# Cross-attention and a binarized FFN on 8 cores: wider first loads, constants moved ahead, FFN products in plain f32, residual as two f32r parts

**Profiler page.** How to read it: one execution, slowest core, us unless ns; L and a number is a source line. 1 busy time by engine, 2 the same in 40 slices (tenths; PEclk the granted TensorE clock), 3 DMA queues, 4 the chain that set the end, 5 groups by cost and what they waited for, 6 DMA issues and landing times.

```text
span 52.0 us, 1096 instructions; the slowest of 8 cores (48.7 to 52.0 us)
## 1 busy us (share of the span) xinstructions
PE 44.4 (85%) x422; PEld 34.4 (66%) x422; DVE 27.7 (53%) x74; ACT 22.9 (44%) x42; POOL 23.2 (45%) x51
## 2 busy tenths in 40 slices
PE   1999629488999897999999999979989999999800
PEld 1434024173996576985869778858968999999600
DVE  3814026571299979799920503303796096967420
ACT  0640002403000689990829981029229578971000
POOL 5910505888688293069268960000797005050000
PEclk9999999999999999999999999999997559999999
DMA  0399778999984000000000000000000000000023
GB/s 0 44 308 194 186 183 248 336 325 366 323 321 170 17 0 0 13 0 0 0 0 6 13 0 0 0 0 0 13 6 0 0 0 0 0 0 0 0 100 102
DMA packets 2165, 4.25 MB, mean 82 GB/s; under 512 B 240, under 2 KB 1776, under 8 KB 1904
## 3 DMA queue, kind: packets, MB, share of 16 engines
q1 hardware_dynamic: 1872, 3.93, 24.5%
q10 hardware_dynamic: 288, 0.26, 2.5%
HBM read 3.93 MB, written 0.26 MB: 81 GB/s over the span
## 4 chain that ended last, share of the span: by engine, by line
PE 57%; DVE 11%; POOL 11%; issue 8%; DMA 7%; ACT 1%; POOLq 0%; DVEq 0%
PE bank L584 12%; PE bank L708 11%; PE bank L553 7%; DMA x_in<-x 7%; PE bank L723 6%; PE bank L572 6%; PE bank L538 4%; DVE part_max L431 4%; POOL rstd L239 3%; PE bank L613 3%; PE bank L669 2%; POOL v_ones L286 2%; DVE stats L401 2%; DVE y L527 2%; PE bank L694 1%
## 5 line engine op out<-in xcount | busy, mean ns | idle before, releaser
L431 DVE TRANSPOSE_TENSOR_REDUCE part_max<-bank 128x16 f32<-128x512 f32 (+2 forms) x12 | 6.2, 564 | 1.5 <-PE bank L560 1.5
L584 PE MATMUL bank<-v_ones,probs 128*64 128x68 f32 (+1 forms) x176 | 6.6, 229 | 0.0
L553 PEld LDWEIGHTS bank<-q_t,k_diag 64*128 64x128 f32 x80 | 5.6, 187 | 1.2 <-ACT q_t L351 0.7
L340 ACT ACTIVATE probs<-bank 128x512 f32<-128x512 f32 (+2 forms) x12 | 5.1, 500 | 2.7 <-PE bank L572 2.7
L584 PEld LDWEIGHTS bank<-v_ones,probs 128*64 128x64 f32 (+1 forms) x176 | 5.4, 127 | 1.3 <-issue 0.6
L553 PE MATMUL bank<-q_t,k_diag 64*128 64x160 f32 (+4 forms) x80 | 5.8, 279 | 0.5 <-issue 0.3
L534 PE MATMUL bank<-ones 128*128 128x512 f32 x6 | 5.0, 992 | 1.1 <-DVE ones L471 1.1
L351 ACT ACTIVATE k_t<-bank,second 128x320 f32<-128x320 f32 x2 | 1.1, 528 | 10.7 <-PE bank L538 10.7
L388 ACT ACTIVATE hid<-bank,second,alpha 128x256 f32<-128x256 f32 x8 | 4.3, 563 | 1.5 <-PE bank L708 1.5
L252 POOL COPY v_ones<-v_t 32x320 f32<-32x320 f32 x8 | 3.6, 446 | 2.3 <-DVE v_t L425 2.1
L345 ACT ACTIVATE sign<-w 128x1024 fp32r<-128x1024 f32 x4 | 4.3, 1063 | 0.0
(11 more groups left out here) (88 smaller groups left out, 89.0 us busy)
## 6 DMA issues: line engine op xcount, KB each, us to landing
w<-w_t SPq DMA_DIRECT2D x2, 1024.0 KB, 11.1
first<-ctx_wk SPq DMA_DIRECT2D x2, 224.0 KB, 4.8
x_in<-x ACTq DMA_DIRECT2D x2, 128.0 KB, 5.0
wv<-wv_t SPq DMA_DIRECT2D x2, 128.0 KB, 6.6
wo<-wo_t SPq DMA_DIRECT2D x1, 256.0 KB, 12.3
y_out<-y SPq DMA_DIRECT2D x2, 128.0 KB, 1.8
second<-wq_tables SPq DMA_DIRECT2D x1, 186.0 KB, 6.2
wk<-wk_t SPq DMA_DIRECT2D x1, 128.0 KB, 6.5
```

The costliest lines, as they stand in the source:

```text
L340: act.activation(probs[:, u, 2 * NQ * n + a:2 * NQ * n + b], score_bank(u, n)[:, a:b], ACT.Exp, scale=SCALE).then_inc(probs_ready, 1)
L431: own.mark(dve.tensor_reduce(top[:, (2 * NQ * n + a) // KB:(2 * NQ * n + b) // KB], score_bank(u, n)[:, a:b].rearrange("p (a b) -> p a b", ...
L553: pe.matmul(score_bank(u, n)[:, at + KB * i0:at + KB * i1], k_diag[rows, m, j, :], q_t[rows, m, KB * i0:KB * i1], start=(k == 0), stop=Fal ...
L584: return pe.matmul(to[q0 % P:q0 % P + width, at + ROW * side:at + ROW * (side + 1)], probs[:, u, slot + q0:slot + q0 + width], v_ones[:, u ...
```

**Old kernel.**

| what | value |
|---|---|
| time, median of 3 | 53.86 us (53.7 to 54.21) |
| the profiled execution: its own time | 54.0 us |
| the profiled execution: span of its slowest core (core 4) | 52.0 us |
| spans of the 8 cores | 48.7 to 52.0 us |
| mean granted TensorE clock, cores 0, 5, 7 | 1.000 |
| mean granted TensorE clock, the other five | 0.966 to 0.967 |
| busy, core 4: PE, DVE, ACT, POOL | 44.4, 27.7, 22.9, 23.2 us |
| chain that ended last, core 4: share of PE | 57% |

**Reference program.**

```python
x = x + attention(layernorm(x), ctx, ctx)       # 16 heads of 16, keys within 64 of the query
x = x + ffn(layernorm(x))                       # D = 256, H = 1024
# ffn: weights replaced by alpha * sign(w), alpha = mean(|w|) of each output row
h   = gelu(einsum('bsd,hd->bsh', x, alpha1 * sign(w1)) + b1)
out = einsum('bsh,dh->bsd', h, alpha2 * sign(w2)) + b2
```

**Modification.** x is loaded as one transfer ahead of the others on the sync queue, instead of two on ScalarE's; the first key/weight pack becomes one transfer; the first half of the value weights joins the second pack, and the other three half-matrices of weights are one transfer. GpSimd builds quad_ones and key16 before the first inverse square roots, and clears the second half of v_ones and sets its ones after its first masked keys. The projection of values is issued in two halves around the scores, and half of the heads of values 1 are placed by VectorE. The maxima of units 2 and 3 are taken one unit after the other. The residual is split into two f32r parts, multiplied with an f32r identity. The FFN takes n2_t and hid as they are, in plain f32 matmuls, with sign weights stored as f32. The sums for alpha1 are 256 columns wide instead of one.

```diff
 @block.sync
-            for c in range(C):
-                sp.dma_start(first[:, c, :], ctx_wk[:, c, :]).then_inc(first_loaded[c], 16)
+            sp.dma_start(x_in[:, :, :], x).then_inc(x_loaded, 16)
+            sp.dma_start(first[:, :, :], ctx_wk).then_inc(first_loaded, 16)
             sp.dma_start(second[:, :], wq_tables).then_inc(second_loaded, 16)
-            sp.dma_start(wv[:, 0, :, :], wv_t[:, 0, :, :]).then_inc(wv_loaded[0], 16)
-            sp.dma_start(wk1[:, :, :], wk_t).then_inc(wk1_loaded, 16)
-            sp.dma_start(wq1[:, :, :], wq_t).then_inc(wq1_loaded, 16)
-            sp.dma_start(wv[:, 1, :, :], wv_t[:, 1, :, :]).then_inc(wv_loaded[1], 16)
+            sp.dma_start(rest[:, :, :, :], w_rest).then_inc(rest_loaded, 16)
...
 @block.gpsimd
-            pool.memset(v_ones[:, 2:UNITS, :, :], 0.0).then_inc(v_zeroed_pool, 1)
-            own.wait()
-            rstds(stats1_ready, rstd1_ready, mv1, rstd1)
...
+            i.then_inc(keys_made, 1)
             for p in range(HU):
                 r = slice(KB * p, KB * (p + 1))
                 i = pool.memset(quad_ones[r, r].bitcast(F32), 1.0)
             i.then_inc(quads_made, 1)
...
+            own.wait()
+            rstds(stats1_ready, rstd1_ready, mv1, rstd1)
...
             key_block(0, HU - 1).then_inc(k_diag_pool, 1)
+            pool.memset(v_ones[:, 2:UNITS, :, :], 0.0).then_inc(v_zeroed_pool, 1)
...
+            values(0, range(HU))
...
-            values(1)
+            values(1, range(HU // 2, HU))
...
 @block.vector
+            for u in (2, 3):
+                for n in range(BANKS):
+                    bank_max(u, n)
+                unit_max(u)
             turn_values(1)
...
+            for p in range(HU // 2):
+                i = value_columns(dve, 1, p)
+            i.then_inc(v_ready_dve, 1)
+            dve.wait_ge(x_bo_ready, 1)
+            own.mark(dve.tensor_copy(x_hi[:, :, :], x_bo[:, :, :]))
+            own.wait()
+            dve.tensor_tensor(x_lo[:, :, :], x_bo[:, :, :], x_hi[:, :, :].bitcast(F32),
+                              ALU.subtract).then_inc(x_split, 1)
...
 @block.tensor
+            def residual(t):
+                for n, half in enumerate((x_hi, x_lo)):
+                    pe.matmul(bank[proj_bank[t]][:, 0:D], ident_r[:, :], half[:, t, :], start=(n == 0), stop=False,
+                              skip_group_check=True)
...
-            def total_size(size, b, n, made, last):
-                ins = pe.matmul(bank[b][:, n:n + 1], size[:, P * n:P * (n + 1)], ones[:, 0:1], start=True, stop=True)
+            def total_size(size, b, n, made, last, width):
+
+                ins = pe.matmul(bank[b][:, n:n + width], size[:, P * n:P * (n + 1)],
+                                part(ones[:, :], [0, -(-width // P)], [1, min(width, P)]), start=True, stop=True)
...
-                total_size(size1, alpha1_bank, n, alpha1_made, FC - 1)
+                total_size(size1, alpha1_bank, n, alpha1_made, FC - 1, NQ)
...
-                for h in halves:
-                    for c in range(C):
-                        if n == 0:
-                            pe.wait_ge((n2_hi_ready, n2_lo_ready)[h], len(norm2_pieces) - C + 1 + c)
-                        ins = pe.matmul(bank[hidden_bank[n % RING]][:, 0:NQ], sign1[:, c, P * n:P * (n + 1)],
-                                        (n2_hi, n2_lo)[h][:, c, :], start=(h == 0 and c == 0),
-                                        stop=(h == 1 and c == C - 1))
...
+                    ins = pe.matmul(bank[hidden_bank[n % RING]][:, 0:NQ], sign1[:, c, P * n:P * (n + 1)],
+                                    n2_t[:, c, :], start=(c == 0), stop=(c == C - 1))
+                ins.then_inc(hidden_made, 1)
...
-                    ins = pe.matmul(bank[ffn_bank[c]][:, 0:NQ], sign2[:, n, P * c:P * (c + 1)],
-                                    (hid_hi, hid_lo)[h][:, n, :], start=(n == 0 and h == 0),
-                                    stop=(n == FC - 1 and h == 1))
-                return ins
+                pe.wait_ge(sign2_ready, 1 + n // (FC // 2))
+                pe.wait_ge(hid_ready, n + 1)
+                return pe.matmul(bank[ffn_bank[c]][:, 0:NQ], sign2[:, n, P * c:P * (c + 1)], hid[:, n, :],
+                                 start=(n == 0), stop=(n == FC - 1))
```

More of the change, by code:

```diff
@@ L56 @@
 C_BIAS = C_EDGE + 2 * KB
-C_END = C_BIAS + 4 * C + FC
+C_WV = C_BIAS + 4 * C + FC
+C_END = C_WV + C * P
 ROW = HALF + HU
@@ L85, in xattn_ffn_kernel @@
         bank = [ctx.enter_context(nc.psum_tensor(f"bank{i}", [P, 512], F32)) for i in range(8)]
-        norm1_bank, k_bank, q_bank, v_bank = (3, 4), 6, (5, 6), (7, 6)
+        norm1_bank, k_bank, q_bank, v_bank = (3, 4), 6, (5, 6), 7
         score_bank = lambda u, n: bank[BANKS * (u % 2) + n]
-        context_cols = lambda m, t: (bank[7], 2 * ROW * t) if m == 0 else (bank[2 - t], 0)
-        turned_bank = lambda m, t: (bank[6], P * t) if m == 0 else (bank[4 + t], 0)
+        context_cols = lambda m, t: (bank[6], 2 * ROW * t) if m == 0 else (bank[2 - t], 0)
+        turned_bank = lambda m, t: (bank[7], P * t) if m == 0 else (bank[4 + t], 0)
         proj_bank, alpha1_bank, alpha2_bank = (0, 3), 6, 7
@@ L96, in xattn_ffn_kernel @@
         second = sb("second", [P, C_END])
-        wk1, wq1 = sb("wk1", [P, C, P]), sb("wq1", [P, C, P])
-        wv = sb("wv", [P, C, C, P])
+        rest = sb("rest", [P, 3, C, P])
         wo = sb("wo", [P, C, D])
         w1, w2 = sb("w1", [P, C, F]), sb("w2", [P, FC, D])
-        sign1, sign2 = sb("sign1", [P, C, F], F32R), sb("sign2", [P, FC, D], F32R)
+        sign1, sign2 = sb("sign1", [P, C, F]), sb("sign2", [P, FC, D])
         abs1, abs2 = sb("abs1", [P, C, F]), sb("abs2", [P, FC * D])
@@ L109, in xattn_ffn_kernel @@
         bq, bk, bv, b2 = (second[:, C_BIAS + C * i:C_BIAS + C * (i + 1)] for i in range(4))
-        b1 = second[:, C_BIAS + 4 * C:C_END]
+        b1 = second[:, C_BIAS + 4 * C:C_WV]
+        wk1, wq1 = rest[:, 0, :, :], rest[:, 1, :, :]
+        wv = (second[:, C_WV:C_END].rearrange("p (c n) -> p c n", c=C), rest[:, 2, :, :])
         head_mask = second[:, C_HEAD:C_HEAD + HU]
         delta = second[:, C_DELTA:C_DELTA + KB]
-        ident = sb("ident", [P, P])
+        ident, ident_r = sb("ident", [P, P]), sb("ident_r", [P, P], F32R)
         quad_ones = sb("quad_ones", [P, P], F32R)
@@ L121, in xattn_ffn_kernel @@
         x_in, x_bo = sb("x_in", [P, TT, D]), sb("x_bo", [P, TT, D])
+        x_hi, x_lo = sb("x_hi", [P, TT, D], F32R), sb("x_lo", [P, TT, D], F32R)
         stats1, mv1, rstd1 = sb("stats1", [P, TT, 6]), sb("mv1", [P, TT, 2]), sb("rstd1", [P, TT])
@@ L136, in xattn_ffn_kernel @@
         norm2 = sb("norm2", [P, TT, D])
[L137 to L144, removed]
+        n2_t, hid = sb("n2_t", [P, C, NQ]), sb("hid", [P, FC, NQ])
+        x_loaded, first_loaded, second_loaded, rest_loaded = (
+            sem(n) for n in ("x_loaded", "first_loaded", "second_loaded", "rest_loaded"))
         w1_loaded, w2_loaded, bo_loaded, wo_loaded = (
@@ L159, in xattn_ffn_kernel @@
         k_diag_dve, k_diag_pool = sem("k_diag_dve"), sem("k_diag_pool")
-        v_turned, v_ready = sem("v_turned"), sem("v_ready")
-        x_bo_ready = sem("x_bo_ready")
+        v_turned, v_ready, v_ready_dve = sem("v_turned"), sem("v_ready"), sem("v_ready_dve")
+        x_bo_ready, x_split, ident_r_ready = sem("x_bo_ready"), sem("x_split"), sem("ident_r_ready")
         scored = [sem(f"scored{s}") for s in range(2)]
@@ L175, in xattn_ffn_kernel @@
         stats2_ready, rstd2_ready, norm2_ready = sem("stats2_ready"), sem("rstd2_ready"), sem("norm2_ready")
-        norm2_turned, n2_hi_ready, n2_lo_ready = sem("norm2_turned"), sem("n2_hi_ready"), sem("n2_lo_ready")
-        hidden_made, hid_ready, hid_hi_ready = (sem(n) for n in ("hidden_made", "hid_ready", "hid_hi_ready"))
-        hid_lo_dve, hid_lo_pool = sem("hid_lo_dve"), sem("hid_lo_pool")
+        norm2_turned, n2_t_act, n2_t_dve = sem("norm2_turned"), sem("n2_t_act"), sem("n2_t_dve")
+        hidden_made, hid_ready = sem("hidden_made"), sem("hid_ready")
         ffn_summed, y_ready = sem("ffn_summed"), sem("y_ready")
@@ L187, in norm2_piece, with value_columns @@
             return turned, (slice(None), slice(chunks[0], chunks[-1] + 1), slice(P * t, P * (t + 1)))
[L189 to L193, removed]
+        def value_columns(eng, m, p):
+            r = slice(KB * p, KB * (p + 1))
+            return eng.tensor_copy(part(v_ones[r, 2 * m, 0, DH * p:], [NJ * ROW, 2], [ROW, NJ], [1, DH]),
+                                   v_t[r, m, :].rearrange("k (j s d) -> k s j d", j=NJ, s=2))
         class Own:
@@ L245, in key_block, with values @@
                                           head_mask[:, p:p + 1], 1.0, ALU.mult, ALU.mult)
-            def values(m):
+            def values(m, heads):
                 pool.wait_ge(v_turned, m + 1)
[L250 to L253, removed]
+                for p in heads:
+                    i = value_columns(pool, m, p)
```

(131 more changed lines are left out.)

32 lines of the change are left out of this document (4 added, 28 removed).

**Outcome.** Run time went up by 9.2%.

The changed kernel takes 58.9 us (median of 4; before 53.79 us in the same comparison). The ratio is 1.0918, with a 95% interval of 1.0838 to 1.0998: it is 9% slower. The profiled execution took 58.95 us, its slowest core (core 1) spans 57.2 us, and all eight cores lie between 56.3 and 57.2 us at a granted clock of 0.994 to 1.000.

The account below looks back on a forecast made before the run. TensorE was taken to bound the kernel almost everywhere after the first scores, the loads and GpSimd before them. 53.9 - 2.2 + 0.4 - 0.4 + 4.7 + 1.0 = 57.4 us, 8 times in 10 between 55.8 and 59.0.

Parts of the forecast that it names:

- Main cause: FFN: 64 f32r matmuls (7.6 us) become 32 plain f32 ones (13.8 us), +6.2 us, +4.7 us net of the clock.
- The rival: FFN: plain f32 with sign weights costs no more than two f32r passes, 0.24 us; about 51 us; faster by over 1%: 0.06.
- The clock: FFN's start: wide sums keep TensorE busy just before, so 1.5 us comes back on the slowest cores.
- Residual, output projection and sums: Between first residual product and FFN: residual in f32r parts -0.4 us, wide sums about +1.0 us after closer packing.
- the start: Before the first scores: x first in line and constants built while it travels bring the scores about 2.2 us earlier.
- the middle: First scores to residual: values placed on VectorE between maxima and q of half 1, and shared v bank, +0.4 us.
- a clock that dips again: FFN: if the granted clock dips again there, the time is about 58.9 us.

**Why the prediction was right in its direction and 1.5 us short.**

**Main cause, foreseen.** The change is slower because it puts plain f32 matmuls of 256 columns (32 of them, 0.43 us each) in the place of the FFN's 64 f32r ones (0.119 us each), in a stage where TensorE is busy without a gap. With the FFN put back alone, the changed kernel took 52.86 us in place of 58.9, 0.9931 of the kernel before; with the FFN in plain f32 alone, the kernel before took 59.25 us, 1.118. The FFN's stretch at full clock is 8.25 us with f32r parts and 14.52 us in plain f32: 6.3 us, where the prediction had 6.2 from the products alone. Net of the clock it had +4.7 us, and the slowest core shows +4.75 us (9.77 to 14.52 us). The Trainium skill ("FP8 and Floating Point Precision", section "TensorE Precision Notes") says that true FP32 takes four passes through the array. The trace agrees in kind: 0.43 us is 3.6 times 0.119 us.

**The rival fell.** That a plain f32 product with sign weights would cost no more than two f32r ones (a time near 51 us) is refuted by the trace: twelve of them (24 records) took 5.19 us.

**The clock, foreseen.** Before, the granted clock was 0.53 for 3.65 us at the FFN's start on core 4, and the prediction counted on the wide sums to prevent that. They do. With wide sums added to the kernel before, 1 core of 48 had a lowered mean clock (under 0.98), where 29 of 64 had without them; with narrow sums in the changed kernel, 3 of 24 had, one in each execution, where none of 24 had with wide ones, and none of 144 in three further variants of the changed kernel that kept them. A plain f32 FFN does not do it: with only that put into the kernel before, 13 of 16 cores were low.

**Residual, output projection and sums, forecast at +0.6 us together, measured at +0.35 us.** The parts came out differently. The wide sums cost 1.35 us in both kernels: from the first residual product to the FFN it is 8.08 us in place of 6.73 in the kernel before, and 7.08 us in place of 5.73 in the changed one. The prediction had 1.0 us for them, some closer packing included. The residual in f32r parts gave 0.38 us in this stretch (7.08 us against 7.46 with the f32 residual), and 0.4 had been forecast. What is left, 0.6 us, is by difference what the new order around the output projection gave; it was not tried by itself.

**The sums and the clock cancel.** The kernel before with wide sums took 53.83 us, ratio 1.0108, and the changed kernel with narrow ones 59.16 us in place of 58.9, with intervals that overlap.

**Failed step: the start, forecast at -2.2 us, measured at -1.24 us from slowest core to slowest core.** The prediction took x and GpSimd's constants for all that stood ahead of the scores. The norm of x was indeed done by 6.46 us, but TensorE's next instruction was the key projection, and its pack of weights and keys, now queued behind x, landed only at 7.05 us. So the key projection began at 7.09 us, where it had begun at 7.41 us before: 0.32 us of the gain lie ahead of it. The other 0.92 us lie behind it, and there VectorE's first masked-key block took 1.80 us, where such a block takes 0.37, beside GpSimd's masked keys and its clearing of v_ones, which the change had moved there. The scores began 0.65 us after the queries were ready, on every core. The landing time and this slow block are read from the trace; neither was tried by itself. Part of the -1.24 us is also due to which core was the slowest: over the eight cores of the two profiles the median start of the scores moved only from 11.93 to 11.27 us, and the median start of the key projection not to the earlier side at all (6.26 to 6.44 us).

**Failed step: the middle, forecast at +0.4 us, measured at +1.45 us.** This is the stretch from the first scores to the residual. The prediction looked at the moved values and the shared bank, and counted the split of the residual on TensorE only. VectorE made x_lo, the low part of the residual, beside GpSimd's sum of |w1|, which stretched it from 0.69 to 2.73 us, and behind it the division and TensorE's transposes came late: TensorE stood still for 1.24 us. With the sum held back until x_lo was made the stretch took 19.84 us and the kernel 57.51 us; with no split at all, 19.85 us and 58.0 us. Both against 21.15 us and 58.9 us. So x_lo is 1.3 of the 1.45 us, and the moved values with all else cost 0.15.

**Numbers that agree by chance.** The two failed steps together are 2.0 us, and the smaller ones take a part of them back: 0.25 us in the stretch with the sums, 0.1 us behind the last product, and 0.25 us by which the time of the profiled execution lies closer to its span (1.75 us above it, before 2.0). The prediction also gave about 58.9 us for a clock that dips again. The time came out there, but no core of the profiled execution had a mean clock under 0.994: that agreement is luck.

What stays open: with narrow sums the clock fell on 29 of 64 cores in the kernel before and on 3 of 24 in the changed kernel. Something else in the change helps to hold it, perhaps the denser order around the output projection; this wasn't tried.

**What to carry to other kernels.**

Where TensorE is the limit, count a product by its columns times what its type costs in a row of this very kernel, before anything else: here one f32 product in place of two f32r ones freed VectorE and made the stage 1.8 times as long (8.25 to 14.52 us). When work is moved to VectorE or GpSimd, look at what the other of the two does at that moment. If they are slow together, order the two by a semaphore: here it took 1.4 us off the kernel, and the later of the two results was not yet wanted. Work that only keeps TensorE's clock up has to be paid on every core (1.35 us here), and brings only what the slowest core gets back (1.5 to 1.7 us here). Before a stage's cost is read off two chains of waits, see that both are cut at the same event: a chain can leave TensorE while TensorE still has work.

**What the runs showed of the hardware that was not expected.**

VectorE and GpSimd nearly exclude each other for some pairs of instructions. A subtraction of two f32 tiles, 128x512, took 0.69 us alone and 2.73 us beside a GpSimd addition of 2.42 us. A multiplication by a column, 128x320, took 0.37 us, and 1.80 us beside the end of a like multiplication on GpSimd (0.53 us) and a GpSimd memset of 1.23 us. In both cases the extra time (2.04 and 1.43 us) is about the length of what GpSimd did meanwhile, not a share of it. Other pairs run side by side without a loss. In the kernel before, VectorE's reciprocal and multiplications of the division, which read PSUM, took 0.26 and 0.49 us (two together) beside the same addition, and 0.25 and 0.49 us in the changed kernel, where they came after it.

The Trainium skill ("SBUF — State Buffer", section "SBUF: two separate sides") describes a port pair that VectorE and GpSimd share as an exclusive lock, held for a whole instruction by the one that starts first; VectorE contends for it in a two-port mode, or with two SBUF inputs against a GpSimd instruction that reads SBUF. By that rule x_lo waits for GpSimd's addition to end and then runs; the trace agrees, since the addition ended at 29.41 us and x_lo at 29.96 us, and the run with the two in sequence removed the delay.
